# Moving the division by the softmax sums from the token stages into the attention stages

## The chip, the core and the metric

The kernel runs on one core of one Trainium2 chip. The metric is the device time of one execution in microseconds (us). PE is the matrix engine, DVE the vector engine, ACT the scalar engine, POOL is GpSimd, and SP the engine whose queue issues nearly all transfers.

## The reference

The input is 16 sequences of 1024 tokens with 256 channels, all float32. Two attentions and two feed-forward layers follow each other, each on layer-normalised input with a residual:

```python
x = x + attn_a(layernorm(x), W_qkv, W_out)     # 16 heads of 16 channels, causal
x = x + ffn(layernorm(x), kernel, bias, a, b)  # x @ int4(kernel) + bias + (x @ a) @ b
x = x + attn_b(layernorm(x), Wq, Wk, Wv, Wo)   # RoPE, 4 key/value heads for 16, no mask
x = x + ffn(layernorm(x), kernel, bias, a, b)
# attention: softmax(q k^T * scale) v, heads joined, times the output weights
```

## The kernel before

Six stages run one after the other, each a block of its own with five instruction streams that meet at a barrier: the weights; the projections of layer a (`project_phase`, "t1"); attention a (`attention_phase`, causal); a token stage ("t2"), `residual_phase` with `project`; attention b; and a second token stage without `project` ("t3").

**Attention.** The 16 heads of a sequence are four groups of `G = 4` heads, so each attention goes through 64 groups. One group has one window. In it PE computes transposed scores (L1270), ACT takes their exponentials (L1363), in attention a POOL zeroes the later keys of the diagonal tiles (`affine_select`, L1206), and PE multiplies values by these (L1288). The value operand `v_ones` has 16 value columns and 16 columns of ones for each head, so the 128 rows of `out_tile` (L1346) hold for each head 16 rows of unnormalised output and 16 rows of the softmax sum. Beside this PE computes plain scores of the groups to come (L1257), whose row maxima DVE takes (`maxima`, L1409 and L1415): in the window of group g DVE goes through the second half of the units of group g+1 and the first half of those of g+2. `join_maxima` comes at unit 1, POOL splits the result in `split_maxima` (L1215 to L1222), and `turn_maxima` comes at unit `TURN_AFTER`; SP places the maxima with eight transfers (`place_max`, L1144), without which PE can't begin the next window. SP then loads operands of the next sequence (L1122 to L1131) and stores all 128 rows of `out_tile` (L1150).

**Token stages.** A tile is 512 tokens; there are 32. `rounds` goes through 32 + STAGES - 1 steps, and in a step every engine works on several tiles, each in another stage. In `residual_phase` the stages are RECIP (load the sums, DVE reciprocals L920, their store), DIVIDE (a read back that spreads each reciprocal over its head's 16 rows, `spread_recip` L652, and the POOL product L880), ATTEND (PE times the output weights, L727; DVE adds x and takes the statistics, L941 to L935; ACT normalises, L820), FFN, and in t2 the projections and RoPE of layer b. Each engine's order is the order of the calls in its `body`. The POOL product of tile t has a wait of its own beside the one for its data:

```python
def divide(t, r, k):
    wait(pool, offset_ready["a"], t)
    pool.wait_ge(wide_loaded[k % 2], 16 * EC * (2 * r + k // 2 + 1))
    nc.gpsimd.tensor_tensor(att[k][:, :, :], att[k][:, :, :], recip_wide[k][:, :, :], ALU.mult)\
        .then_inc(att_ready, 1)
```

`offset_ready["a"]` reaches t when DVE has finished the statistics of tile t-1. `out_projection` of tile t on PE waits for `att_ready` and for `x1_ready` of tile t-1.

## Time and profile before

| | us |
|---|---|
| median of 3 runs | 5321.63 |
| lowest and highest run | 5316.67, 5322.38 |
| the profiled execution, its own time | 5321.78 |
| its span in the trace | 5320.1 |

| stage | from | to |
|---|---|---|
| attention a (to the last copy of its output) | about 330 | 1960.5 |
| token stage t2 (from its first transfer) | 1964.4 | about 2500 |
| attention b (from its first transfer to its last copy) | 2501.9 | 4944.4 |
| token stage t3 (from its first transfer) | 4948.2 | 5320.1 |

Times in the trace count from the start of the span. A row of the timeline gives start, duration, engine, line, operation and tiles; the bracket at its end is how long the engine had been idle, and what ended that. A row of the windows gives each engine's busy time in a stretch, then PE's granted clock (1.00 is 2.4 GHz), the mean busy share of the 16 DMA engines, and GB/s.

### The profile page before, as it was taken

How to read it: one execution, taken by the hardware profiler on the slowest of the kernel's cores; microseconds unless marked ns; L12 is line 12 of the kernel's file. 1: busy time of each engine (PE TensorE's matmuls, PEld its weight loads, DVE VectorE, ACT ScalarE, POOL GpSimd, SP SyncE). 2: the span in 40 equal slices, each digit the busy share in tenths (PEclk: the TensorE clock that was granted, in tenths of full speed). 3: DMA queues.
4: the chain of work that ended last, by engine and by line, in shares of the span. 5: the costliest groups of instructions: out<-in, count | busy, mean ns of one | idle time of the engine just before them, and what ended most of it. 6: DMA issues, size and time to landing. Idle time of an engine off the chain costs nothing. (4 is left out here: it accounts for less than half of the span.)

```text
span 5320.1 us, 125582 instructions
## 1 busy us (share of the span) xinstructions
PE 4826.4 (91%) x46168; PEld 1762.4 (33%) x46168; DVE 4719.9 (89%) x9072; ACT 4199.1 (79%) x8044; POOL 1248.4 (23%) x2879
## 2 busy tenths in 40 slices
PE   7978898888888969997899999999999999999587
PEld 4632222222222226774122222222222222222466
DVE  7879999999999948998999999999999999997244
ACT  3538888888888865664699999999999999999333
POOL 0004444344344436776000000000000000000244
PEclk8979999999999989998899999999999999999899
DMA  5742222222222226664011101111110111110465
GB/s 174 244 141 66 70 62 68 68 62 73 62 65 71 62 61 202 200 200 116 23 31 36 37 29 37 29 37 33 33 38 29 37 30 36 38 29 23 144 211 172
DMA packets 364375, 422.41 MB, mean 79 GB/s; under 512 B 113456, under 2 KB 258384, under 8 KB 363760
## 3 DMA queue, kind: packets, MB, share of 16 engines
q1 hardware_dynamic: 363760, 414.38, 26.6%
q8 instruction: 365, 5.98, 0.5%
q14 instruction: 250, 2.05, 0.1%
HBM read 233.73 MB, written 178.26 MB: 77 GB/s over the span
## 5 line engine op out<-in xcount | busy, mean ns | idle before, releaser
L1415 DVE TENSOR_REDUCE b_bank_max<-b_scores 128x2 f32<-128x1024 f32 x2048 | 2339.1, 1218 | 38.8 <-PE b_scores L1257 38.6
L1363 ACT ACTIVATE b_probs<-b_scores_t 128x512 f32<-128x512 f32 x4096 | 2226.7, 597 | 164.0 <-PE b_scores_t L1270 79.3
L1363 ACT ACTIVATE a_probs<-a_scores_t 128x512 f32<-128x512 f32 (+1 forms) x2560 | 1284.1, 555 | 292.4 <-PE a_scores_t L1270 266.8
L1288 PE MATMUL b_out_acc<-b_probs,b_v_ones 128*32 128x256 f32 x16384 | 1309.2, 391 | 45.8 <-issue 24.1
L1409 DVE CUSTOM_DVE_ANT_0 a_added<-a_scores,hide 128x128 bf16<-128x128 f32 (+3 forms) x2048 | 910.1, 487 | 92.8 <-PE a_scores L1257 72.8
L1257 PE MATMUL b_scores<-b_k_ops,b_q_ops 48*128 48x512 f16 x4096 | 793.1, 384 | 44.4 <-DVE b_bank_max L1415 26.1
L1270 PE MATMUL b_scores_t<-b_q_ops,b_k_ops 50*128 50x512 f16 x4096 | 801.0, 387 | 17.0 <-ACT b_probs L1363 14.2
L1288 PE MATMUL a_out_acc<-a_probs,a_v_ones 128*32 128x256 f32 (+1 forms) x10240 | 763.5, 370 | 2.1 <-ACT a_out_tile L1346 2.1
L1206 POOL TENSOR_SCALAR_AFFINE_SELECT a_probs<-a_probs 128x128 f32<-128x128 f32 x2048 | 556.6, 292 | 607.7 <-ACT a_probs L1363 598.1
L1257 PE MATMUL a_scores<-a_k_ops,a_q_ops 48*128 48x512 f16 (+3 forms) x3072 | 521.0, 336 | 129.8 <-DVE a_bank_max L1415 55.1
L1415 DVE TENSOR_REDUCE a_bank_max<-a_scores 128x2 f32<-128x1024 f32 x512 | 624.4, 1219 | 10.7 <-PE a_scores L1257 1.9
L1288 PEld LDWEIGHTS b_out_acc<-b_probs,b_v_ones 128*32 128x32 f32 x16384 | 324.6, 108 | 911.6 <-issue 496.8
L1270 PE MATMUL a_scores_t<-a_q_ops,a_k_ops 50*128 50x512 f16 (+3 forms) x3072 | 468.9, 329 | 64.8 <-ACT a_probs L1363 45.3
L1270 PEld LDWEIGHTS b_scores_t<-b_q_ops,b_k_ops 50*128 50x128 f16 x4096 | 198.9, 93 | 903.3 <-ACT b_probs L1363 867.4
L1195 POOL COPY b_v_ones<-b_v_in 128x128 f32<-128x128 f32 x64 | 18.5, 290 | 1388.1 <-DMA b_v_in<-v_b 1275.1
L1257 PEld LDWEIGHTS a_scores<-a_k_ops,a_q_ops 48*128 48x128 f16 x3072 | 150.7, 93 | 534.8 <-DVE a_bank_max L1415 140.3
L1288 PEld LDWEIGHTS a_out_acc<-a_probs,a_v_ones 128*32 128x32 f32 x10240 | 203.5, 108 | 347.1 <-issue 272.1
L1270 PEld LDWEIGHTS a_scores_t<-a_q_ops,a_k_ops 50*128 50x128 f16 x3072 | 136.4, 93 | 309.8 <-ACT a_probs L1363 249.5
L880 POOL TENSOR_TENSOR t_att<-t_att,t_recip_wide 128x1024 f32<-128x1024 f32 x64 | 161.6, 2525 | 320.9 <-DVE t_offset_a L935 210.2
L1215 POOL TENSOR_SCALAR b_row_shift<-b_row_max 128x32 f32<-128x32 f32 x64 | 18.4, 288 | 915.5 <-DVE b_row_max L1392 915.5
L727 PE MATMUL t_y_ffn<-w_ffn,t_flip_f 128*128 128x256 f32 x1024 | 231.6, 379 | 1.3 <-DVE t_x L955 1.3
L1257 PEld LDWEIGHTS b_scores<-b_k_ops,b_q_ops 48*128 48x128 f16 x4096 | 205.8, 96 | 69.6 <-DVE b_bank_max L1415 50.0
(159 smaller groups left out, 4045.4 us busy)
## 6 DMA issues: line engine op xcount, KB each, us to landing
t_x_tile<-in_x SPq DMA_DIRECT2D x64, 512.0 KB, 4.2
attended_a<-a_out_tile SPq DMA_DIRECT2D x64, 512.0 KB, 3.8
attended_b<-b_out_tile SPq DMA_DIRECT2D x64, 512.0 KB, 2.7
a_q_ops<-q_parts_a SPq DMA_DIRECT2D x384, 64.0 KB, 2.7
a_k_ops<-k_parts_a SPq DMA_DIRECT2D x384, 64.0 KB, 2.8
b_q_ops<-q_parts_b SPq DMA_DIRECT2D x384, 64.0 KB, 2.2
q_parts_a<-t_part SPq DMA_DIRECT2D x128, 128.0 KB, 3.4
k_parts_a<-t_part SPq DMA_DIRECT2D x128, 128.0 KB, 2.7
```

The source lines that it names most:

```text
L727: mm = nc.tensor.matmul(dst[:, s, :], lhs[:, c, s * P:(s + 1) * P], rhs[:, c, :], start=(c == 0 and not begun), stop=(c == EC - 1), skip_g ...
L880: nc.gpsimd.tensor_tensor(att[k][:, :, :], att[k][:, :, :], recip_wide[k][:, :, :], ALU.mult)\
L1195: nc.gpsimd.tensor_copy(v_ones[g][:, :, :, 0:D], v_in[g][:, :, :, :]).then_inc(v_ready, 1)
L1206: nc.gpsimd.affine_select(out=diagonal, in_=diagonal, compare_op=ALU.is_ge, fill=0.0, base=0, pattern=[[1, P]], channel_multiplier=-1).the ...
L1215: nc.gpsimd.tensor_scalar(row_shift[:, :], row_max[g % 2][:, :, :, :].rearrange("p s j i -> p (s j i)"), 1.0 / SHIFT, None, ALU.mult).then ...
L1257: mm = nc.tensor.matmul(scores[(g * U + n) % SM][:, side, 0:hi - lo], q_ops[g][rows, jj, P * i:P * (i + 1)], k_ops[g][rows, jj % KP, lo:hi ...
L1270: mm = nc.tensor.matmul(scores_t[(G * NB * g + first + side) % ST][:, at:at + hi - lo], k_ops[g][rows, jj % KP, P * i:P * (i + 1)], q_ops[ ...
L1288: mm = nc.tensor.matmul(out_acc[32 * j:32 * j + 32, to:to + queries], v_ones[g][:, i, j % KH, :], probs[(g * NB + n) % NB_BUF][:, j, at:at ...
L1363: nc.scalar.activation(probs[(g * NB + n) % NB_BUF][:, j, 0:WIDTH[n]], scores_t[(G * NB * g + x) % ST][:, 0:WIDTH[n]], ACT.Exp, scale=unsc ...
L1409: ins = nc.vector.tensor_tensor_reduce(added[2 * (n % SM) + side][:, 0:hi - lo], bank[:, side, 0:hi - lo], const["hide"][:, BANK - (hi - l ...
L1415: ins = nc.vector.tensor_reduce(dst, bank[:, :, 0:hi - lo], AX.X, ALU.max)
```

## The change

The token stages lose RECIP and DIVIDE: no sums, no reciprocals, no spreading, no POOL product. `attended` now holds finished rows, 256 for a sequence, so one transfer loads a tile of it; `load` is called two tiles ahead of ATTEND, and PE waits for `loaded` itself. Each attention gets four `out_tile` buffers and does for each group: four small transfers of its sum rows (`load_sums`), one DVE reciprocal of 128x32, a store and a spreading read (`spread_recip`), one POOL product of 128x1024 (`divide`), and four stores of 16 rows each.

```diff
-    RECIP, DIVIDE, ATTEND, FFN = range(4)
+    ATTEND, FFN = range(2)
+    AHEAD = 2
...
-                    for c in range(EC):
-                        src = attended[bass.ds((b * NG + 2 * c) * P, 2 * P), cols]
-                        sp.dma_start(att[k][:, c, :], src.rearrange("(h r) t -> h r t", r=32)[:, 0:D, :])\
-                            .then_inc(loaded[k % 2], 16)
+                    sp.dma_start(att[k][:, :, :], attended[bass.ds(b * E, E), half * BANK:(half + 1) * BANK]
+                                 .rearrange("(c p) t -> p c t", p=P)).then_inc(loaded[k], 16)
...
                 def out_projection(t, r, k):
-                    pe.wait_ge(att_ready, t + 1)
+                    pe.wait_ge(loaded[k], 2 * 16 * (r + 1))
                     wait(pe, x1_ready, t)
...
+    RECIP_AFTER = U // 4
+    RECIPS = 1
...
+                def load_sums(group):
+                    out = out_tile[group % NG]
                     sp.wait_ge(out_copied, HALVES * (group + 1) + 1)
+                    wait(sp, recip_ready, RECIPS * group)
+                    for j in range(G):
+                        row = 2 * D * j + D
+                        sp.dma_start(sums[32 * j:32 * j + 32, :],
+                                     out[row:row + 1, :].rearrange("o (a c) -> o a c", c=32)).then_inc(sums_loaded, 16)
+                def spread_recip(group):
+                    rows = recip_scr[bass.ds(group * G, G), :]
+                    sp.wait_ge(recip_ready, RECIPS * (group + 1))
+                    sp.dma_start(rows.rearrange("j (a c) -> (j a) c", c=32), recip[:, :]).then_inc(recip_stored, 16)
+                    wait(sp, divided, group)
+                    sp.wait_ge(recip_stored, 16 * (group + 1))
+                    sp.dma_start(recip_wide[:, :],
+                                 rows.rearrange("j (o t) -> j o t", o=1).broadcast_to([G, 2 * D, T]))\
+                        .then_inc(wide_loaded, 16)
...
+                        if group >= 2:
+                            store(group - 2)
+                        if group >= 1:
+                            spread_recip(group - 1)
                         if not last:
...
-                        store(b, g)
+                        load_sums(group)
...
+                store(BATCH * NG - 2)
+                spread_recip(BATCH * NG - 1)
+                store(BATCH * NG - 1)
...
+                def divide(group):
+                    out = out_tile[group % NG]
+                    pool.wait_ge(wide_loaded, 16 * (group + 1))
+                    nc.gpsimd.tensor_tensor(out[:, :], out[:, :], recip_wide[:, :], ALU.mult).then_inc(divided, 1)
...
                         split_maxima(b + (g + 1) // NG, (g + 1) % NG)
+                    if group >= 2:
+                        divide(group - 2)
                     hide_later_keys(b, g, range(NB // 2, NB))
...
+                def reciprocals(group):
+                    dve.wait_ge(sums_loaded, 16 * G * (group + 1))
+                    wait(dve, recip_stored, 16 * group)
+                    nc.vector.reciprocal(recip[:, :], sums[:, :]).then_inc(recip_ready, 1)
...
+                        if group >= 3 and n == RECIP_AFTER:
+                            reciprocals(group - 3)
```

Two semaphores are merged into others of the same engine, which moves no instruction. PE has the same rows in the same order in both kernels; the other queues are as follows.

SP in attention a, between the maxima of one window and the first operands of the next sequence, before:

```order
L1150 DMA attended_a<-a_out_tile 128x1024 [waits a_out_copied]
L1144 DMA a_q_ops<-a_max_turned 2x16x32 [waits a_max_ready]
L1144 DMA a_q_ops<-a_max_turned 2x16x32 x7
L1122 DMA a_q_ops<-q_parts_a 16x2x1024 [waits a_scores_t_ready]
L1128 DMA a_k_ops<-k_parts_a 16x2x1024
```

and after:

```order
L1102 DMA a_q_ops<-a_max_turned 2x16x32 [waits a_max_ready]
L1102 DMA a_q_ops<-a_max_turned 2x16x32 x7
L1134 DMA attended_a<-a_out_tile 16x1024 [waits a_divided]
L1134 DMA attended_a<-a_out_tile 16x1024 x3
L1120 DMA recip_a<-a_recip 128x32 [waits a_recip_ready]
L1124 DMA a_recip_wide<-recip_a 128x1x1024 [waits a_divided,a_recip_stored]
L1080 DMA a_q_ops<-q_parts_a 16x2x1024 [waits a_scores_t_ready]
L1086 DMA a_k_ops<-k_parts_a 16x2x1024
```

The stores of `attended_a`, one store of `recip_a` and one spreading read now stand ahead of the twelve operand loads, each with its wait.

DVE in attention a, from the turned maxima on, after the change (before, the row RECIPROCAL is absent):

```order
L1387 STREAM_TRANSPOSE a_max_turned<-a_max_parts 128x64 [waits a_max_split]
L1426 TENSOR_REDUCE a_bank_max<-a_scores 128x2 [waits a_scores_ready]
L1420 ISA a_added,a_bank_max<-a_scores,hide 128x128 [waits a_scores_ready]
L1420 ISA a_bank_max 128x1
L1420 ISA a_added,a_bank_max<-a_scores,hide 128x128
L1420 ISA a_bank_max 128x1
L1402 RECIPROCAL a_recip<-a_sums 128x32 [waits a_sums_loaded,a_recip_stored]
L1426 TENSOR_REDUCE a_bank_max<-a_scores 128x2 [waits a_scores_ready]
L1420 ISA a_added,a_bank_max<-a_scores,hide 128x256 [waits a_scores_ready]
```

The reciprocal stands between two units of the maxima.

POOL in attention a, between the first and the second half of the diagonal tiles, after the change (before, the last row is absent):

```order
L1185 COPY a_v_ones<-a_v_in 128x32x16 [waits a_v_loaded3,a_probs_free]
L1205 TENSOR_SCALAR a_row_shift<-a_row_max 128x32 [waits a_max_found]
L1210 CAST a_max_parts<-a_row_shift 128x32 [waits a_max_step,a_max_ready]
L1212 TENSOR_TENSOR a_max_parts<-a_row_shift,a_max_parts 128x32 [waits a_max_step]
L1220 TENSOR_TENSOR a_out_tile<-a_out_tile,a_recip_wide 128x1024 [waits a_wide_loaded]
```

The product of the group two windows back follows the split of the maxima.

POOL in t3, before:

```order
L886 TENSOR_TENSOR t_x_bias<-t_x_3,w_bias 128x1024 [waits t3_x2_ready,t3_x1_ready]
L880 TENSOR_TENSOR t_att<-t_att,t_recip_wide 128x1024 [waits t3_wide_loaded1,t3_offset_ready_a]
L886 TENSOR_TENSOR t_x_bias<-t_x_0,w_bias 128x1024 [waits t3_x2_ready,t3_x1_ready]
L880 TENSOR_TENSOR t_att<-t_att,t_recip_wide 128x1024 [waits t3_wide_loaded0,t3_offset_ready_a]
L886 TENSOR_TENSOR t_x_bias<-t_x_1,w_bias 128x1024 [waits t3_x2_ready,t3_x1_ready]
L880 TENSOR_TENSOR t_att<-t_att,t_recip_wide 128x1024 [waits t3_wide_loaded1,t3_offset_ready_a]
```

and after:

```order
L848 TENSOR_TENSOR t_x_bias<-t_x_3,w_bias 128x1024 [waits t3_x2_ready,t3_x1_ready]
L848 TENSOR_TENSOR t_x_bias<-t_x_0,w_bias 128x1024 [waits t3_x2_ready,t3_x1_ready]
L848 TENSOR_TENSOR t_x_bias<-t_x_1,w_bias 128x1024 [waits t3_x2_ready,t3_x1_ready]
L848 TENSOR_TENSOR t_x_bias<-t_x_2,w_bias 128x1024 [waits t3_x2_ready,t3_x1_ready]
L848 TENSOR_TENSOR t_x_bias<-t_x_3,w_bias 128x1024 [waits t3_x2_ready,t3_x1_ready]
```

Every second row, the product of a tile, is gone with its wait for `t3_offset_ready_a`.

## Rows read from the trace of the kernel before

**Rows 1.** The page's first part: busy us (share), instructions
```profile
PE 4826.4 (91%) x46168; PEld 1762.4 (33%) x46168; DVE 4719.9 (89%) x9072; ACT 4199.1 (79%) x8044; POOL 1248.4 (23%) x2879
```

**Rows 2.** Windows: us, busy per engine, granted clock, DMA share, GB/s
```profile
1000.00:1372.00 372.00, 333.85 (x3850) 103.08 (x3850) 350.99 (x1115) 312.03 (x632) 150.76 (x540) 1.00 0.24 66
5150.00:5200.00 50.00, 40.00 (x201) 33.90 (x200) 25.13 (x64) 16.92 (x30) 23.31 (x10) 1.00 0.70 210
```

**Rows 3.** Timeline, one tile of the last stage (start us, us, engine, line)
```profile
5263.37 2.35 POOL L880 TENSOR_TENSOR t_att<-t_att,t_recip_wide 128x1024 f32<-128x1024 f32 x1 [5.39 <-DVE t_offset_a L935]
5265.77 3.72 PE L727 MATMUL t_y_att<-w_out_b,t_att 128*128 128x256 f32 x16 [2.00 <-POOL t_att L880]
5269.33 1.04 PE L720 MATMUL t_flipped<-ident,t_norm_a 128*128 128x128 f32 x8
5270.20 3.62 PE L727 MATMUL t_y_ffn<-w_ffn,t_flip_f 128*128 128x256 f32 x16
5273.42 2.35 POOL L880 TENSOR_TENSOR t_att<-t_att,t_recip_wide 128x1024 f32<-128x1024 f32 x1 [5.39 <-DVE t_offset_a L935]
```

**Rows 4.** Timeline, last stage, PE: first and last tile's product with the output weights
```profile
4973.04 6.21 PE L727 MATMUL t_y_att<-w_out_b,t_att 128*128 128x256 f32 x16 [28.73 <-POOL t_att L880]
...
5295.93 3.72 PE L727 MATMUL t_y_att<-w_out_b,t_att 128*128 128x256 f32 x16 [2.00 <-POOL t_att L880]
```

**Rows 5.** Timeline, middle stage, PE: the same product in three late tiles
```profile
2420.36 3.62 PE L727 MATMUL t_y_att<-w_outT,t_att 128*128 128x256 f32 x16
...
2435.19 3.62 PE L727 MATMUL t_y_att<-w_outT,t_att 128*128 128x256 f32 x16
...
2449.97 3.40 PE L727 MATMUL t_y_att<-w_outT,t_att 128*128 128x256 f32 x15
```

**Rows 6.** Timeline, from attention b's last copy to the last stage's first product
```profile
4944.38 0.58 ACT L1346 COPY b_out_tile<-b_out_acc 128x512 f32<-128x512 f32 x1 [1.24 <-PE b_out_acc L1288]
...
4948.24 0.58 SPq L624 DMA_DIRECT2D t_sums<-attended_b  x1
...
4957.26 0.55 DVE L920 RECIPROCAL t_recip<-t_sums 128x64 f32<-128x64 f32 x1 [66.94 <-DMA t_x_tile<-x_mid]
...
4970.65 2.34 POOL L880 TENSOR_TENSOR t_att<-t_att,t_recip_wide 128x1024 f32<-128x1024 f32 x1 [80.60 <-DMA t_recip_wide<-recip_b]
```

**Rows 7.** DMA tenths, 40 slices of 4948:4975; issues: KB, us to landing
```profile
DMA  0023388799540000213334579985555421424558
...
b_v_in<-v_b SPq DMA_DIRECT2D x64, 64.0 KB, 1.9
...
recip_a<-t_recip SPq DMA_DIRECT2D x32, 32.0 KB, 2.2
```

**Rows 8.** Line 920, the reciprocals (ns min/median/max)
```profile
L920 DVE RECIPROCAL t_recip<-t_sums x64: 541/553/555, 1972.7 to 5275.1; 128x64 f32<-128x64 f32 x64
```

**Rows 9.** Timeline, attention a: POOL, PE and DVE around 1015 us
```profile
1012.50 0.24 POOL L1222 TENSOR_TENSOR a_max_parts<-a_row_shift,a_max_parts 128x32 f16<-128x32 f32 x1
1016.59 0.29 POOL L1206 TENSOR_SCALAR_AFFINE_SELECT a_probs<-a_probs 128x128 f32<-128x128 f32 x1 [3.85 <-ACT a_probs L1363]
...
1016.10 0.39 PE L1257 MATMUL a_scores<-a_k_ops,a_q_ops 48*128 48x512 f16 x2 [0.38 <-DVE a_bank_max L1415]
1017.99 0.39 PE L1257 MATMUL a_scores<-a_k_ops,a_q_ops 48*128 48x512 f16 x2
...
1016.53 1.23 DVE L1415 TENSOR_REDUCE a_bank_max<-a_scores 128x2 f32<-128x1024 f32 x1
1020.11 0.56 DVE L1409 CUSTOM_DVE_ANT_0 a_added<-a_scores,hide 128x384 bf16<-128x384 f32 x1 [0.46 <-PE a_scores L1257]
```

**Rows 10.** A GpSimd product of the middle stage; DVE's addition of x, all tiles
```profile
2206.89 2.76 POOL L880 TENSOR_TENSOR t_att<-t_att,t_recip_wide 128x1024 f32<-128x1024 f32 x1
...
L941 DVE TENSOR_TENSOR t_x<-t_y_att,t_x_tile x64: 1206/1225/1226, 1995.8 to 5299.7; 128x1024 f32<-128x1024 f32 x64
```

**Rows 11.** Waits, attention b, 3000 to 3370 (us, times, longest)
```profile
DVE b_bank_max L1415 <- PE b_scores L1257: 4.7, 15, 0.4
```

More of the change, by code:

```diff
@@ L570, in residual_phase @@
         x_tile = four("x_tile", [P, SUB, E])
-        sums, recip = four("sums", [P, BANK // 8]), four("recip", [P, BANK // 8])
-        att, recip_wide = four("att", [P, EC, BANK]), four("recip_wide", [P, EC, BANK])
+        att = four("att", [P, EC, BANK])
         x1, x2 = four("x1_", [P, SUB, E]), two("x2_", [P, SUB, E])
@@ L585, in residual_phase @@
         y_ffn = ps("y_ffn", [P, SUB, E])
-        loaded, recip_stored, wide_loaded, x2_stored = sems("loaded"), sem("recip_stored"), sems("wide_loaded"), sems("x2_stored")
-        recip_ready, att_ready, y_att_ready = sem("recip_ready"), sem("att_ready"), sem("y_att_ready")
+        loaded, x2_stored = [sem(f"loaded{k}") for k in range(4)], sems("x2_stored")
+        y_att_ready = sem("y_att_ready")
         x1_ready, x2_ready = sem("x1_ready"), sem("x2_ready")
@@ L591, in residual_phase @@
         std_ready = {m: sem(f"std_ready_{m}") for m in norms}
-        rstd_done = {m: sem(f"rstd_done_{m}") for m in norms}
         offset_ready = {m: sem(f"offset_ready_{m}") for m in norms}
@@ L619, in load @@
                     b, half, row = rows_of(t, r, k)
-                    cols = slice(half * BANK, (half + 1) * BANK)
-                    wait(sp, recip_ready, t - 1)
-                    apart(sp, const["spare"])
-                    rows = attended[bass.ds(b * NG * P, NG * P), cols]
-                    sp.dma_start(sums[k][:, :], rows.rearrange("(h r) (c t) -> h r c t", r=32, c=8)[:, D, :, :])\
-                        .then_inc(loaded[k % 2], 16)
                     wait(sp, y_att_ready, t - 3)
                     apart(sp, const["spare"])
-                    for c in range(EC):
-                        src = attended[bass.ds((b * NG + 2 * c) * P, 2 * P), cols]
-                        sp.dma_start(att[k][:, c, :], src.rearrange("(h r) t -> h r t", r=32)[:, 0:D, :])\
-                            .then_inc(loaded[k % 2], 16)
+                    sp.dma_start(att[k][:, :, :], attended[bass.ds(b * E, E), half * BANK:(half + 1) * BANK]
+                                 .rearrange("(c p) t -> p c t", p=P)).then_inc(loaded[k], 16)
                     wait(sp, x1_ready, t - 3)
@@ L679, in store_v @@
                         .then_inc(v_stored, 16)
-                load(0, 0, 0)
+                for t in range(AHEAD):
+                    load(t, t // 4, t % 4)
                 def body(i, n, u):
-                    ahead, recips = tile_at(i, n, u, RECIP - 1), tile_at(i, n, u, RECIP)
+                    ahead = tile_at(i, n, u, ATTEND - AHEAD)
                     multiply, rotate = tile_at(i, n, u, MULTIPLY), tile_at(i, n, u, ROTATE)
-                    if recips:
-                        store_recip(*recips)
                     if ahead:
                         load(*ahead)
-                    if recips:
-                        spread_recip(*recips)
                     if project and rotate:
@@ L916, in _ @@
             def _(dve):
-                def reciprocals(t, r, k):
-                    dve.wait_ge(loaded[k % 2], 16 * (EC + 2) * (2 * r + k // 2 + 1))
-                    wait(dve, recip_stored, 16 * (t - 3))
-                    nc.vector.reciprocal(recip[k][:, :], sums[k][:, :]).then_inc(recip_ready, 1)
                 def spread_of(m, src, t, r, k):
@@ L1087, in attention_phase @@
         probs = [sb(f"probs{k}", [P, G, BANK]) for k in range(NB_BUF)]
-        out_tile = [sb(f"out_tile{k}", [P, T]) for k in range(2)]
+        out_tile = [sb(f"out_tile{k}", [P, T]) for k in range(NG)]
+        sums, recip_wide = sb("sums", [P, T // 32]), sb("recip_wide", [P, T])
+        recip = sb("recip", [P, T // 32])
         bank_max = [sb(f"bank_max{k}", [P, 2, 2, PAIRS, NT]) for k in range(2)]
@@ L1158, in batch_row @@
                             place_max(b + 1, 0)
+                        if group >= 2:
+                            store(group - 2)
+                        if group >= 1:
+                            spread_recip(group - 1)
                         if not last:
[L1160 removed]
+                            sp.wait_ge(scores_t_ready, NB * G * (group + 1))
                             apart(sp, const["spare"])
                             load(b + 1, g)
[L1163 removed]
+                            sp.wait_ge(v_ready, group + 1)
                             apart(sp, const["spare"])
                             load_v(b + 1, g)
[L1166 to L1169 removed]
+                        load_sums(group)
                 for g in range(NG):
@@ L1245, in _ @@
                     window(BATCH - 1, g, True)
+                divide(BATCH * NG - 2)
+                divide(BATCH * NG - 1)
             @block.tensor
@@ L1344, in copy_out @@
                     if h == 0:
-                        act.wait_ge(out_stored[g % 2], 16 * (b * NG // 2 + g // 2 + 1))
-                    nc.scalar.copy(out_tile[g % 2][:, h * BANK:(h + 1) * BANK], out_acc[:, :]).then_inc(out_copied, 1)
+                        wait(act, out_stored[g % 2], 16 * G * (group // 2 - 1))
+                    nc.scalar.copy(out_tile[g][:, h * BANK:(h + 1) * BANK], out_acc[:, :]).then_inc(out_copied, 1)
                 def window(b, g, before):
@@ L1427, in _ @@
                 turn_maxima(BATCH - 1, NG - 1)
+                for group in range(BATCH * NG - 3, BATCH * NG):
+                    reciprocals(group)
 def build(nc, x, qkvT, outT, q_b, k_b, v_b, out_b, ffn, bias, lora_aT, lora_b, cos_q, sin_q, cos_k, sin_k, out):
```

84 lines of the change are left out of this document (32 added, 52 removed).

## The prediction

> **What bounds the kernel now.** I read the page's busy times first, then the windows, then the timeline of each stage, because the division leaves two stages and enters two others. The page shows PE busy for 91% of the span, DVE for 89%, POOL for 23% [rows 1]. Such shares say nothing about one stage, so the windows come next [rows 2]. In attention a, DVE is busy 351 of 372 us and PE 334; in the last token stage t3 PE is busy 40 of 50 us and DVE half the time, while the DMA engines are at 0.70. So t3 is bound by no engine, and a chain of waits must set its pace.
>
> The timeline of one tile shows the chain [rows 3]. The GpSimd product starts at 5263.37 and takes 2.35 us. PE's product with the output weights starts behind it at 5265.77, after 2.00 us of idleness that POOL ended. DVE then adds x and takes the statistics, and when the offset is done, the next GpSimd product starts at 5273.42, after 5.39 us of idleness that the offset ended. The distance is 10.05 us: product, PE, DVE statistics, product. From the first tile's PE product (4973.04) to the last one's (5295.93) are 31 tiles in 322.9 us [rows 4], 10.42 each, since the first ones are slower.
>
> In t2 the same product follows at 14.83 us (2420.36 to 2435.19), and at 14.78 (2435.19 to 2449.97) where the last reciprocal had already been made [rows 5]. No idle mark stands at these rows: PE works without a gap, and t2 is bound by PE.
>
> **Part 1: t3 loses the product and its wait.** Without the product PE's order alone remains: the output product, eight transposes, the FFN product. From the rows, the first takes 3.56 us up to the transposes (5265.77 to 5269.33), the transposes 0.87 up to the FFN product (5270.20), and the FFN product, which has the same 16 matmuls of 128x256, again 3.56: together 7.99 us [rows 3]. The output product of tile t+1 waits for the sum x1 of tile t, which is ready some 5 us after that tile's start, and the norm that the transposes need is from the tile before; neither is late at 7.99. DVE has about 5.2 us of work for a tile (half of [rows 2]'s 10), and POOL keeps 2.35. So 31 x 7.99 = 247.7 instead of 322.9: **-75.2 us**. PE is at 1.00 of its clock where it works gaplessly (attention a, [rows 2]), and I expect that here. The transfers shrink from some 2.1 to 1.5 MB a tile; 211 GB/s in [rows 2] times 10.05 is 2.1 MB, and 1.5 MB in 7.99 us is 190 GB/s, less than now, so the loads two ahead arrive.
>
> **Part 2: t2.** PE stays the bound. Only the 0.05 us between the two distances of [rows 5] goes: 32 x 0.05 = **-1.6 us**. The product and the reciprocal lie beside PE and give nothing.
>
> **Part 3: the two transitions.** At the head of t3, the first transfer is issued at 4948.24, everything of tile 0 has landed at 4957.26, the product starts at 4970.65, and PE at 4973.04 [rows 4, 6]. Now PE can start with the landing, less 0.7 us for the sums' transfer, at 8.3 us instead of 24.8: -16.5 us. But the last group's division now stands at the end of the attention. After the last copy (4944.38) today 3.9 us pass to the next stage. In the new chain follow: the copy 0.6; four small transfers issued at some 0.4 each, and landing 1.9 after the last [rows 7]: 3.6; the reciprocal 0.5; its store 2.2 [rows 7]; the spreading read; the product 2.35 [rows 3]; four stores, 3.5; the barrier 0.6. The read needs a price. Today's reads are of eight rows each, and while they run, behind the loads of the next tile (4966 to 4970) the DMA engines stand at 5, 5, 5, 5, 4, 2 tenths [rows 7]: half of the 16 work. These slices hold 2.6 x 0.675 us x 16 = 28 engine-us for 512 KB. The new read spreads four rows, and if its engines go with its rows, four engines need 7 us, with 1.5 for latency 8.5. The sum is 21.7 instead of 3.9, +17.8, so each transition costs 1.3, the two **+2.6 us**. With all 16 engines the read would take 3.3 us and the two transitions together would bring 8 us.
>
> The Trainium skill (DMA: Bandwidth & Descriptors, section "Why a DMA increments its semaphore by 16 and not by 1") says that a transfer uses the largest number of engines, up to 16, that divides the slowest dimension on both sides: four here. It speaks against this change's form of the read, and the tenths above agree with it for eight. By it the sum stays as I have it; without it, at 16 engines, it would be 5243.
>
> **Part 4: attention a.** Three engines get work. ACT gets none, and no longer waits for a store.
> DVE gets one reciprocal of 128x32 in a window. Only 128x64 is in the trace, 0.553 us [rows 8]. It can't be under half of that or over the whole; I take 0.35, since a fixed part stays. It stands at unit 6. There DVE's reduction starts at 1016.53 and ends 1.23 later, at 1017.76; PE issues the unit that reuses the buffer at 1017.99, with no idle mark [rows 9]. So 0.23 us are free, and 0.12 reach PE. The rest dies at 1020.11, where DVE waits for PE. 61 windows: **+7 us**; with the whole 0.55 on the path it would be +34, with 0.28 about +3.
> POOL gets a product of 2.35 us, 2.76 where DVE slows it [rows 10]. It starts behind the split (1012.50 + 0.24) and ends at 1015.5 at the latest; the next diagonal tile comes at 1016.59, where POOL had waited for ACT [rows 9]. It hides, by 1.1 us.
> Does the product slow DVE? DVE's addition of x, from PSUM and one SBUF tile, took 1206 to 1226 ns in all 64 tiles, half of them beside POOL's work of t2 [rows 10]. DVE's maxima read PSUM and at most one SBUF operand too, so I take nothing; a DVE that stood still beside each product would be the bound, 2.35 us a window.
> SP gets some 7 us of issues and one wait for a landing ahead of twelve operand loads. These are for the next sequence, three windows later. The nearest to need is the value operand: by my count of issues at 0.4 us and a landing of about 2 it comes some 3 us later, and POOL needs it only ahead of the next window's split. The maxima are placed before the new transfers, so PE's next window isn't delayed.
>
> **Part 5: attention b.** In ten windows DVE waited 4.7 us for PE, 0.47 each, and no PE wait for DVE is in that view [rows 11]. A reciprocal of 0.35 fits: **0**. With 0.55 it would be 64 x 0.08 = 5. POOL is nearly idle there.
>
> **Sum:** -75.2 - 1.6 + 2.6 + 7 = -67.2. The profiled execution took 5321.8 (span 5320.1), and its median neighbour 5321.6, so both are the same basis: **5254 us**.
>
> **The rivals.**
> *DVE pays in full.* The waits around the reciprocal, and the time to fill and empty, make it 0.45 us, all on the path in both attentions: (61 + 64) x 0.45 = +56 instead of +7. For it speaks that DVE is busiest of all there; against, the waits of [rows 9, 11]. 5303 us.
> *t3 doesn't reach PE's pace.* A late load or the chain through DVE keeps it at 9 us: 31 x 1 = +31. For it speaks the DMA share of 0.70; against, that the bytes fall. 5285 us.
> *Slower than before: the product stands before the diagonal tiles.* If it starts late in attention a (its spread reciprocals or the value operand land late on a queue that now waits for a landing), ACT's exponentials are masked, and released to PE, only after it. With all 2.76 us in 61 windows: +168, so 5422 us. Against it stand the 1.1 us of cover and the spread one window ahead. It decides from (67 / 61) = 1.1 us a window on the path.
> *The change doesn't do what it says*: PE's output product in t3 would still be released late, by SP's loads behind its own waits for stores. Then the gain of part 1 is below 20 us: 5310 or more.
>
> **How the numbers follow.** The forecast 0.68; DVE in full 0.11; t3 at 9 us 0.13; the slow product 0.04; no effect 0.02; the last 0.02 for a gain beyond the range. 0.2% (10.6 us) is about what a measurement of this kernel tells from no change. Only the slow product is slower by more: 0.04; within 0.2%: 0.02 (5310 or near), faster 0.94. The range: below, no DVE cost (-7), and all 16 engines in the read (-11), so 5236; above it takes in the t3 rival and a little of the DVE one, 5290.
>
> **What would show it.** Right: PE's output products in t3 at 7.9 to 8.0 us, with PE busy for nearly all of the stage at clock 1.00; t2 at 14.8; the windows of attention a 0.1 us longer, those of b as long as now; about 21 us from each attention's last copy to the next stage's first transfer, with a spreading read at 4 of 16 engines; the product of 2.4 to 2.8 us between split and diagonal tiles. Wrong: PE waiting in t3 for a load; diagonal tiles released by POOL itself; windows longer by over 0.5 us in attention a or 0.3 in b; or a change in a stage that I hold untouched.

## The result, and the profile after

The changed kernel is slower, on the other side of the forecast.

| | before | after |
|---|---|---|
| median, us (4 runs each, side by side) | 5322.01 | 5369.44 |
| lowest and highest run | 5316.67, 5324.19 | 5362.57, 5370.92 |
| profiled execution: own time, span | 5321.78, 5320.1 | 5362.57, 5360.8 |
| ratio after / before, 95% interval | | 1.0088 [1.0071, 1.0106] |

The last copies of the attentions and the first transfers of the stages cut both spans into six pieces. The last column is e1_spread16 of the next section: the changed kernel with its spreading read cut into four.

| piece, difference to before in us | predicted | after | e1_spread16 |
|---|---|---|---|
| attention a, to its last copy (before 1960.5) | +7 | **+135.2** | +4.3 |
| from there to the first transfer of t2 (3.9) | +17.8 | +17.2 | +14.0 |
| t2, to the first transfer of b (537.5) | -18.1 | -25.6 | -25.1 |
| attention b, to its last copy (2442.5) | 0 | -1.2 | -2.1 |
| from there to the first transfer of t3 (3.9) | +17.8 | +17.3 | +13.9 |
| t3 (371.9) | -91.7 | -102.2 | -103.1 |
| sum | -67.2 | +40.7 | -98.1 |

So five pieces came out as forecast or better, by 20 us together. Attention a lost 128 us more than forecast, and that turns the sign: the sum is off by 108.

**t3 and the windows.** The windows of the changed kernel, which answer to [rows 2]:

```profile
1000.00:1372.00 372.00, 316.77 (x3520) 94.95 (x3512) 324.85 (x1029) 286.13 (x578) 167.67 (x505) 0.96 0.39 71
5150.00:5200.00 50.00, 50.00 (x258) 44.34 (x257) 28.52 (x73) 22.21 (x40) 15.81 (x7) 1.00 0.67 198
```

In t3 PE is now busy for the whole stretch (before 40 of 50 us). In attention a PE, DVE and ACT all do less in the same 372 us: DVE fell from 351 to 325. An engine that had become the bound would be busier, not idler; so it is a wait. The DMA engines' share rose from 0.24 to 0.39 while the rate only went from 66 to 71 GB/s. The share alone doesn't name the cause: e1_spread16 also has 0.39 there, at 78 GB/s, and loses nothing. The timeline of PE in t3, which answers to [rows 3, 4]:

```profile
5096.97 3.35 PE L696 MATMUL t_y_att<-w_out_b,t_att 128*128 128x256 f32 x7 [27.06 <-DMA t_x_tile<-x_mid]
...
5118.93 3.62 PE L696 MATMUL t_y_att<-w_out_b,t_att 128*128 128x256 f32 x16
5122.38 1.04 PE L689 MATMUL t_flipped<-ident,t_norm_a 128*128 128x128 f32 x8
5123.25 3.62 PE L696 MATMUL t_y_ffn<-w_ffn,t_flip_f 128*128 128x256 f32 x16
...
5336.84 3.62 PE L696 MATMUL t_y_att<-w_out_b,t_att 128*128 128x256 f32 x16
```

No row of the middle tile has an idle mark. Its three parts take 3.45 + 0.87 + 3.46 = 7.78 us, and first to last product are 31 tiles in 239.9 us, 7.74 each.

**A transition.** Timeline from the last copy of attention b to the first transfer of t3 (start, duration, engine, line), against [rows 6]; and under it the tenths of the DMA engines in 40 slices of 5077:5091 with the GB/s of each slice:

```profile
5069.97 0.58 ACT L1348 COPY b_out_tile<-b_out_acc 128x512 f32<-128x512 f32 x1 [1.24 <-PE b_out_acc L1290]
...
5070.65 2.42 SPq L1112 DMA_DIRECT2D b_sums<-b_out_tile  x4
...
5077.10 0.58 SPq L1124 DMA_DIRECT2D b_recip_wide<-recip_b  x1
...
5084.74 2.34 POOL L1220 TENSOR_TENSOR b_out_tile<-b_out_tile,b_recip_wide 128x1024 f32<-128x1024 f32 x1 [30.55 <-DMA b_recip_wide<-recip_b]
...
5091.15 0.38 SPq L621 DMA_DIRECT2D t_att<-attended_b  x1
```
```profile
DMA  0000312222222222222000000000000829568000
GB/s 0 0 0 0 70 59 105 105 94 105 105 117 94 105 105 117 94 105 82 35 0 0 0 0 0 0 0 0 0 0 0 129 59 176 117 129 140 0 0 0
```

Here the spreading read runs alone: two tenths of the engines, some 4 of 16 (4/16 = 0.25), and 7.6 us from its issue to the product that waited for it. I had worked out 7 + 1.5.

**Attention a.** The value operand's tile, first in the changed kernel and then in the one before: who ended POOL's idle time ahead of the copy (us, times), and the time from issue to landing.

```profile
  DMA a_v_in<-v_a: 417.7, 52
  PE a_out_acc L1290: 97.8, 12
DMA to landing us min/median/max: 2.6/9.1/11.8
```
```profile
  DMA a_v_in<-v_a: 68.5, 51
  PE a_out_acc L1288: 2.5, 5
DMA to landing us min/median/max: 2.7/3.1/4.8
```

The value operand lands 6 us later after its issue than before. What that does is seen in one window of the changed kernel, SP, POOL, DVE, PE and ACT by time (the row maxima are joined in the row of `a_row_max`, and their split begins with `a_row_shift`):

```profile
1101.46 0.58 SPq L1124 DMA_DIRECT2D a_recip_wide<-recip_a  x1
...
1107.80 0.35 SPq L1089 DMA_DIRECT2D a_v_in<-v_a  x1
...
1113.47 0.17 DVE L1394 TENSOR_TENSOR a_row_max<-a_bank_max 128x16 f32<-128x16 f32 x1
...
1118.82 0.61 POOL L1185 COPY a_v_ones<-a_v_in 128x512 f32<-128x512 f32 x1 [10.75 <-DMA a_v_in<-v_a]
1119.39 0.29 POOL L1205 TENSOR_SCALAR a_row_shift<-a_row_max 128x32 f32<-128x32 f32 x1
...
1120.45 0.24 DVE L1387 STREAM_TRANSPOSE a_max_turned<-a_max_parts 128x64 f16<-128x64 f16 x1 [3.56 <-POOL a_max_parts L1212]
...
1121.86 0.61 PE L1259 MATMUL a_scores<-a_k_ops,a_q_ops 48*128 48x512 f16 x2 [4.03 <-DVE a_bank_max L1426]
...
1124.06 1.08 ACT L1365 ACTIVATE a_probs<-a_scores_t 128x512 f32<-128x512 f32 x2 [5.04 <-PE a_scores_t L1272]
```

The spreading read is issued 6.3 us ahead of the value operand. DVE has joined the row maxima at 1113.47, but POOL stands before its copy of the value operand until 1118.82, and the split of the maxima is the next thing in POOL's order. DVE waits for the split with its turn, PE with the scores for DVE's banks, and the next window's exponentials for the placed maxima. The same place before the change:

```profile
1111.04 0.29 POOL L1215 TENSOR_SCALAR a_row_shift<-a_row_max 128x32 f32<-128x32 f32 x1 [4.83 <-DVE a_row_max L1392]
...
1131.42 0.61 POOL L1195 COPY a_v_ones<-a_v_in 128x512 f32<-128x512 f32 x1 [1.44 <-DMA a_v_in<-v_a]
1135.75 0.29 POOL L1215 TENSOR_SCALAR a_row_shift<-a_row_max 128x32 f32<-128x32 f32 x1 [3.72 <-DVE a_row_max L1392]
```

POOL was ready 3.7 to 4.8 us before DVE, and 4.7 at the median of all 64 windows. That was the value operand's slack, and it is used up: in 56 of the 64 windows POOL no longer waits for DVE. Windows (from one join of the maxima to the next) were 24.79 us in the mean before and are 26.97, from 24.3 to 30.7. Over the 63 distances that is 137 us, the loss of the first row of the table. PE's granted clock is 0.96 in this stretch in place of 1.00; what part of the loss that carries isn't separated. DVE's waits for PE in a stretch of attention b, ten windows, against [rows 11]:

```profile
DVE b_bank_max L1426 <- PE b_scores L1259: 1.5, 6, 0.3
```

There 4.7 us became 1.5: the reciprocals filled DVE's slack, and the window stayed.

### The profile page after: what moved, and what is told of

Its sections match the earlier page's. It is cut to its first block and busy times, and to the rows that moved or that the text cites. A ratio compares the mean times of both kernels' runs of the same rounds, so it can differ in the third digit from the quotient of the medians.

```text
span 5360.8 us, 126764 instructions
## 1 busy us (share of the span) xinstructions
PE 4864.5 (91%) x46136; PEld 1762.9 (33%) x46168; DVE 4707.8 (88%) x9136; ACT 4197.9 (78%) x8044; POOL 1376.5 (26%) x2943
## 5 line engine op out<-in xcount | busy, mean ns | idle before, releaser
L1290 PE MATMUL a_out_acc<-a_probs,a_v_ones 128*32 128x256 f32 (+1 forms) x10240 | 797.0, 384 | 2.4 <-ACT a_out_tile L1348 2.4
L1259 PE MATMUL a_scores<-a_k_ops,a_q_ops 48*128 48x512 f16 (+3 forms) x3072 | 537.9, 347 | 207.1 <-DVE a_bank_max L1426 134.8
L1272 PE MATMUL a_scores_t<-a_q_ops,a_k_ops 50*128 50x512 f16 (+3 forms) x3072 | 483.8, 339 | 62.2 <-ACT a_probs L1365 42.9
L895 DVE TENSOR_TENSOR t_x<-t_y_att,t_x_tile 128x1024 f32<-128x1024 f32 x64 | 78.4, 1225 | 161.1 <-PE t_y_att L696 161.1
```

Of the source, the lines that this page charges most:

```text
L895: nc.vector.tensor_tensor(x1[k][:, :, :], y_att[:, :, :], x_tile[k][:, :, :], ALU.add)\
L1259: mm = nc.tensor.matmul(scores[(g * U + n) % SM][:, side, 0:hi - lo], q_ops[g][rows, jj, P * i:P * (i + 1)], k_ops[g][rows, jj % KP, lo:hi ...
L1272: mm = nc.tensor.matmul(scores_t[(G * NB * g + first + side) % ST][:, at:at + hi - lo], k_ops[g][rows, jj % KP, P * i:P * (i + 1)], q_ops[ ...
L1290: mm = nc.tensor.matmul(out_acc[32 * j:32 * j + 32, to:to + queries], v_ones[g][:, i, j % KH, :], probs[(g * NB + n) % NB_BUF][:, j, at:at ...
```

## The experiments

Theory: the whole loss is the spreading read of four rows, which lies on four DMA engines and holds up what is queued behind it; the value operand lands late, and POOL's order hands that on to the maxima. Rivals: the product or the reciprocal in attention a; the order of the queue; the number of transfers. For each run below, the kernel before was timed beside it on the same chip (medians 5321.3 to 5323.6). "Window" is the mean window of attention a in us; the landing is in us from issue.

| run | us (range) | ratio to before [95%] | window | value operand lands, median / max |
|---|---|---|---|---|
| e1_spread16 | 5224.6 (5222.2 to 5225.5) | 0.9816 [0.9799, 0.9832] | 24.83 | 3.2 / 4.7 |
| e2_copy_last | 5243.5 (5240.7 to 5247.8) | 0.985 [0.9833, 0.9866] | 25.04 | 9.3 / 11.8 |
| e3_loads_first | 5295.1 (5293.4 to 5304.2) | 0.9953 [0.9936, 0.9969] | 25.88 | 3.0 / 4.4 |
| e4_before_nowait | 5312.8 (5307.5 to 5318.0) | 0.998 [0.997, 0.9989] | | |
| e5_both | 5222.7 (5221.3 to 5225.9) | 0.9816 [0.98, 0.9832] | 24.80 | 3.1 / 4.7 |
| e6_three_recips | 5245.9 (5244.9 to 5247.4) | 0.9858 [0.9842, 0.9875] | 25.12 | 3.2 / 4.9 |
| e7_two_products | 5225.9 (5225.2 to 5227.8) | 0.9821 [0.9805, 0.9838] | 24.80 | 3.1 / 4.8 |
| e8_ahead1 | 5247.0 (5245.5 to 5250.7) | 0.9862 [0.9846, 0.9878] | 24.80 | 3.2 / 4.7 |
| e9_read4_alone | 5325.0 (5320.0 to 5333.5) | 1.0002 [0.9992, 1.0011] | 24.87 | 7.5 / 10.1 |
| e10_read16_alone | 5322.4 (5321.0 to 5326.3) | 1.0 [0.999, 1.0009] | 24.81 | 3.1 / 4.6 |
| e11_loads_first16 | 5223.3 (5221.8 to 5226.4) | 0.9816 [0.98, 0.9833] | 24.82 | 3.0 / 4.9 |
| e12_read4_later | 5420.6 (5401.9 to 5440.9) | 1.0192 [1.0158, 1.0226] | 26.21 | 9.4 / 12.1 |
| e13_read4_at_v | 5350.7 (5338.0 to 5358.4) | 1.005 [1.0032, 1.0068] | 25.25 | 8.8 / 10.5 |

**e1: the read in another form.**

```diff
-sp.dma_start(recip_wide[:, :], rows.rearrange("j (o t) -> j o t", o=1).broadcast_to([G, 2 * D, T]))
+for j in range(G):
+    sp.dma_start(recip_wide[2 * D * j:2 * D * (j + 1), :], recip_scr[bass.ds(group * G + j, 1), :].broadcast_to([2 * D, T]))
```

> The change, with the spreading read cut into four, one for each head, each from one row into 32 partitions. Theory Q (queue): in attention a the one read of four rows keeps a quarter of the DMA engines busy for some 7 us, the value operand behind it lands at 9.2 instead of 3.1 us, and POOL's copy of it holds up the split of the maxima, then DVE, the placed maxima and PE's next window. Cut into four it should use all engines: the value operand lands in 3.5 to 5 us, the windows of attention a are back at 24.7 to 25.0 us instead of 27.1, each transition is some 5 us shorter, 5225 to 5245 us in all. Theory P (product): the GpSimd product between the split and the diagonal tiles costs the time: only the transitions gain, 5355 to 5365 us. Theory S (SP): the issues and the wait ahead of the operand loads cost the time; three more issues make it worse, 5365 to 5400 us.

The same bytes in four transfers whose outer dimension is 32: 145 us faster than the change, and 99 faster than before. The landing is back at 3.2 us and the window at 24.83. Each transition shortens to 17.9 us.

**e2: POOL's order.** In `window` the call `place_v` becomes the last step of the window, behind the masking of the second half of the diagonal tiles.

> The change, with POOL's copy of the value operand moved behind the second half of the diagonal tiles in each window; the transfers stay as they are. Theory Q: the operand still lands at some 9 us, but nothing waits for it: windows of attention a at 24.7 to 25.1 us, 5230 to 5250 us in all. Theory P: no gain, 5365 to 5375 us, as the product stays where it was. Theory S, in the form that late query and key loads hold PE up directly: no gain, 5365 to 5375 us.

The value operand lands as late as ever (9.3 us), yet 126 of the 145 us are back. So the late landing costs because the split of the maxima stands behind the copy; the loss needs both.

**e3: the queue's order.** In `batch_row`, `store` and `spread_recip` move behind `load` and `load_v`.

> The change, with SP's operand loads of the next sequence put ahead of the stores and the spreading read; the read still goes from four rows. Theories Q and S: the value operand lands in 3 to 4 us again and is issued 7 us earlier, windows of attention a at 24.7 to 25.1 us, 5232 to 5250 us. Theory P: 5365 to 5375 us. A landing that stays above 6 us would say that the operand is held by another transfer than the spreading read.

A miss: the value operand is punctual, and still 25.88 us a window. Two other waits took its place. First POOL's timeline of e3, then a row each of DVE, PE and ACT behind it:

```profile
1090.70 2.36 POOL L1220 TENSOR_TENSOR a_out_tile<-a_out_tile,a_recip_wide 128x1024 f32<-128x1024 f32 x1 [3.86 <-DMA a_recip_wide<-recip_a]
1093.01 1.04 POOL L1196 TENSOR_SCALAR_AFFINE_SELECT a_probs<-a_probs 128x128 f32<-128x128 f32 x4
```
```profile
1091.42 0.35 DVE L1402 RECIPROCAL a_recip<-a_sums 128x32 f32<-128x32 f32 x1 [0.86 <-DMA a_sums<-a_out_tile]
...
1092.90 0.39 PE L1259 MATMUL a_scores<-a_k_ops,a_q_ops 48*128 48x512 f16 x2 [0.75 <-DVE a_bank_max L1426]
...
1093.62 2.98 ACT L1365 ACTIVATE a_probs<-a_scores_t 128x512 f32<-128x512 f32 x6 [1.02 <-PE a_scores_t L1272]
```

The spreading read, issued at 1082.10, now lands 8.6 us later; the product waits for it, and four masked tiles come at once behind the product. That is the place that my slower rival named. But DVE's reciprocal waits too, for sums that are queued behind the read, and PE and ACT wait behind DVE. Over attention a DVE waited 92 us for the sums, in e11 (below) 36: 56 us more, where the windows grew by 67. The tiles come 6.2 us behind the split at the median, and in e7 (below) 4.7 us cost nothing. So most of e3's loss can go through the reciprocal; the two waits weren't separated, and no run shows that the late product cost anything.

**e11: the same order with e1's read.**

> e3_loads_first (operand loads ahead of the stores and of the spreading read) with the spreading read cut as in e1_spread16. e3's trace shows the spread reciprocals landing 8.5 us after their issue, GpSimd's product waiting for them 3.4 to 4.8 us ahead of the diagonal tiles, and VectorE's reciprocal waiting for the sums, up to 1.9 us, whose reads stand behind the spreading read. Theory (both waits come from the read on few engines, not from the order): the order no longer matters, 5220 to 5232 us, first window 24.8 to 24.9 us. Rival (the loads in front of the spreading read hold it up by themselves): product and tiles still late, 5240 to 5290 us.

5223.3: with the read cut into four the order of the queue doesn't matter, and both of e3's waits are nearly gone.

**e4: before, without the product's wait for the offset** (in t3 alone: `if project:` ahead of the wait in `divide`).

> The kernel before, where only in t3 the POOL product no longer waits for the statistics of the tile before. If that wait alone set the pace of t3, PE takes over at some 7.8 to 8 us a tile instead of 10.05, and the kernel before becomes 65 to 80 us faster, 5242 to 5257 us, with the division left where it was. If the division's own work (the product beside the bias addition on POOL, 4.7 us a tile, the reciprocal and the 0.6 MB more of transfers a tile) holds t3 too, the tile stays at 9 us or more and the gain is under 35 us, 5287 us or more.

Only 11 us. In a stretch of 250 us of t3 POOL's product now waits for another thing; the waits (us, times, longest) of e4:

```profile
POOL t_att L881 <- DMA t_recip_wide<-recip_b: 108.2, 25, 6.2
DVE t_recip L921 <- DMA t_x_tile<-x_mid: 90.5, 24, 4.9
```

The reciprocal now waits for its tile's loads, and the queue issues the next tile's loads only behind that reciprocal's store: the loads of x are issued at 5208.70, the reciprocal starts at 5214.67, its store is issued at 5215.31, and the next loads of x at 5218.01. That loop takes 9.3 us here and 10.3 a tile in the mean of the stretch, where a tile took 10.4 before. So, by the timeline, a second bound stood just behind the first; no run takes it away alone. My chain of part 1 (product, PE, statistics, product) was right about what ended last, and wrong as the only one.

**e5: e1 and e2 together.**

> The changed kernel with both repairs: the spreading read cut into four reads of one head each, and the GpSimd copy of the value operand moved behind the second half of the diagonal tiles. Theory (the value operand's late landing is the whole loss of the first attention): with the landing back at some 3 us the copy's place no longer matters, so 5220 to 5228 us, the first attention's window 24.8 us, no gain over e1_spread16 (5224.6). Rival (the copy's place holds something of its own, since the copy still waited 60 us in twelve windows with e1's landing): up to 10 us less, 5212 to 5220. Rival 2 (a copy behind the diagonal tiles comes late for the products that read the value operand): 5235 or more.

The two medians, 5222.7 and 5224.6, don't differ by more than their runs scatter. e1, e5 and e11 are the best versions measured.

**e6 and e7: more DVE or POOL work on top of e1.** e6 makes two more reciprocals of the same sums into unused tiles; e7 makes a second product behind the first.

> e1_spread16 with two more VectorE reciprocals of the same 128x32 sums in every attention group (into tiles that nobody reads), some 0.70 us more VectorE work a window, in both attentions. Theory (VectorE does not set the first attention's window, and has some 0.1 us a window left in the second): the first attention stays within 0.1 us a window (+0 to +6 us), the second grows by up to 0.6 us a window (+15 to +38 us); 5240 to 5270 us. Rival (VectorE is the bound of the first attention's window, and a reciprocal is paid in full): +0.7 us in each of 128 windows, about +90 us, 5310. Rival 2 (slack in both): 5225 to 5232.

> e1_spread16 with the GpSimd product of every attention group done twice (the second, into the tile of spread reciprocals, after the first), some 2.5 us more GpSimd work a window, ahead of the second half of the diagonal tiles in the first attention. Theory (one product is covered: the first of these tiles comes 0.6 us after the product's end, so a second product stands some 1.9 us in its way, and the short waits behind it, some 1.5 us in all, take back a part): the first attention grows by 0.4 to 1.9 us a window, +25 to +120 us, the second by nothing; 5250 to 5345 us. Rival (the tiles are not on the path that sets the window): 5223 to 5232.

```profile
1126.02 0.56 DVE L1404 RECIPROCAL a_recip_more<-a_sums 128x32 f32<-128x32 f32 x2
1126.50 0.29 DVE L1405 RECIPROCAL a_recip<-a_sums 128x32 f32<-128x32 f32 x1
```
```profile
1114.13 2.36 POOL L1223 TENSOR_TENSOR a_recip_wide<-a_out_tile,a_recip_wide 128x1024 f32<-128x1024 f32 x1
1116.44 1.03 POOL L1197 TENSOR_SCALAR_AFFINE_SELECT a_probs<-a_probs 128x128 f32<-128x128 f32 x4
```

e6 (first fence, DVE): the three take 0.77 us from start to end (1126.02 to 1126.79) in place of 0.35, so 0.42 more, where I had said 0.70. Attention a pays 0.29 us a window for it, attention b 5.5 us in all (0.09 a window). I had it the other way round: b still has room, a has not. That the total, 5245.9, fell within my 5240 to 5270 is luck. One reciprocal costs at most 0.04 us a window in a (24.80 to 24.83 in e1, e5, e7 and e8 against 24.79), three cost 0.33; so DVE's slack there lies between one and three. e7 (second fence, POOL): nothing, although four masked tiles now come at once, 4.75 us behind the first product's start (1111.69), where in e1 the first came 3.0 us behind it (1115.06 to 1118.06). So a second product of 2.36 us is covered as well, where I had counted 1.1 us of cover in the prediction; the rival was right.

**e8: loads one tile ahead** (`AHEAD = 1`).

> e1_spread16 with the token stages loading their outputs and rows one tile ahead in place of two (AHEAD = 1). Theory (a tile takes 7.8 us in the last stage and its transfers land in 4 to 5.4 us at the median, so one tile ahead is enough nearly everywhere): the last stage's tile stays 7.78 us, 5222 to 5235 us. Rival (the load stands behind the stores of the tile before on the queue, or the landing's longest, 10.7 us, comes often): the product waits for the transfer each time, up to 2 us a tile, +64 us, 5290.

t3 takes 293.7 us in place of 268.8, so the second tile ahead is worth 25 us there. The landing is 5.4 us at the median and a tile 7.8, but PE waits for the transfer at tile after tile. PE's timeline of e8:

```profile
5124.37 3.72 PE L696 MATMUL t_y_att<-w_out_b,t_att 128*128 128x256 f32 x16 [0.38 <-DMA t_x_tile<-x_mid]
...
5132.99 3.72 PE L696 MATMUL t_y_att<-w_out_b,t_att 128*128 128x256 f32 x16 [0.58 <-DMA t_x_tile<-x_mid]
```

**e9, e10, e12, e13: the read alone, in the kernel before.** In attention a one more transfer a group reads four rows 32 times over, 512 KB, into a tile that nobody uses (the form of e9, without its wait for the read before it):

```diff
+def read_spread(n):
+    rows = v_scr[bass.ds(n * P, 2 * G), :].rearrange("(j r) x -> j (r x)", r=2)
+    sp.dma_start(spread_in[:, :], rows.rearrange("j (o t) -> j o t", o=1).broadcast_to([G, 2 * D, T]))
...
```

In e9 and e10 it stands behind `place_max`, ahead of the queue's wait for the transposed scores; in e12 behind that wait; in e13 directly ahead of `load_v`. e10 has it as four transfers, as in e1.

> The kernel before, and in the first attention one more transfer a group, where the change puts its spreading read (behind the turned maxima, ahead of the next operands): 4 rows of 4 KB of the value scratch, each read 32 times over into a 128x1024 tile that nobody uses, 512 KB as one transfer. No reciprocal, no product, no changed stores. Theory (that transfer alone makes the value operand late, and this is the first attention's whole loss): the value operand lands 9 us after its issue at the median, the window grows by 1.6 to 2.3 us, 64 of them: 5322 + 100 to 150 = 5420 to 5475 us. Rival (the loss needs the sixteen-row stores, the reciprocal or the product as well): below 5380 us.

> As e9_read4_alone, with the same 512 KB cut into four transfers whose outer dimension is the 32 repeats of one row. Theory (it is on how few DMA engines the transfer lies, not its bytes): the value operand lands in 3 to 3.5 us at the median and the window stays within 0.1 us: 5320 to 5332 us. Rival (the bytes, or one more transfer ahead in the queue, do it): 5380 us or more.

> e9_read4_alone with the 512 KB read of 4 rows put behind the wait of the queue for the transposed scores, directly ahead of the twelve operand loads, so that it is issued 6.2 us ahead of the value operand (as the change does: 6.3 us) in place of 9.2 us (e9). In e9 the value operand landed in 7.5 us at the median and GpSimd still reached the maxima of the join 1.6 us before VectorE had them. Theory (the loss is how far the landing of the value operand exceeds a slack of 4.8 us on GpSimd, and it lands when the few engines of the read are done, some 8.7 us behind its issue, and a copy of its own): the landing rises to 9 to 11 us, the copy comes 1 to 3.5 us behind the join, the window grows by 0.5 to 2 us, 5340 to 5430 us. Rival (a read on few engines costs nothing alone wherever it stands; the loss needs the stores and the reads of the sums around it): 5318 to 5330 us.

> e9_read4_alone with the read put directly ahead of the load of the value operand, behind the twelve operand loads (0.6 us between the two issues). Theory: the value operand, behind all of the read on its engines, lands some 10.5 to 12 us after its issue, which is 1.5 to 4 us more than the slack allows; the window grows by 2 to 4 us, 5400 to 5550 us, and more than in e12_read4_later. Rival: 5318 to 5330 us.

e9 fell against my theory: no cost, though the landing rose to 7.5 us. POOL's timeline, first e9, then e12:

```profile
1112.91 0.61 POOL L1207 COPY a_v_ones<-a_v_in 128x512 f32<-128x512 f32 x1 [3.61 <-DMA a_v_in<-v_a]
1115.08 0.29 POOL L1227 TENSOR_SCALAR a_row_shift<-a_row_max 128x32 f32<-128x32 f32 x1 [1.55 <-DVE a_row_max L1404]
```
```profile
1117.87 0.61 POOL L1207 COPY a_v_ones<-a_v_in 128x512 f32<-128x512 f32 x1 [6.78 <-DMA a_v_in<-v_a]
1118.44 0.29 POOL L1227 TENSOR_SCALAR a_row_shift<-a_row_max 128x32 f32<-128x32 f32 x1
```

In e9 POOL's mark for DVE is still there, 1.55 us in this window. Over all 64 windows its median is 0.24 us and 20 have none, where before the median was 4.7 and none was without; so the late landing uses the slack up and hardly goes beyond it. e12 moves the same read nearer to the value operand (issues 6.4 us apart at the median, as in the change, in place of 8.7). The landing rises by another 2 us to 9.4, the mark is gone, and the kernel is 99 us slower than the one before it: nothing of the reciprocal, the product or the stores is in it. e13, right ahead of the value operand, costs 29 us, less than e12 and less than I expected. Its operand loads stand ahead of the read and land in 2.7 us (median), in e12 in 5.0; the value operand, with fewer transfers queued between, lands in 8.8.

So the cost rises with the landing: 7.5 us nothing, 8.8 us 29, 9.4 us 99. It isn't simply what exceeds the slack. The means of attention a, from DVE's join of the maxima to POOL's split, beside the window:

| | before | e9 | e13 | e12 | after |
|---|---|---|---|---|---|
| split behind the join, us | 0.38 | 0.74 | 2.27 | 2.83 | 3.22 |
| window, us | 24.79 | 24.87 | 25.25 | 26.21 | 26.97 |

The first 1.9 us of a late split cost 0.46 us a window, and the next 0.95 cost 1.72 more. Why it gets steeper isn't shown; in e12 and the change the operand loads are late as well, and PE's granted clock from 1000 to 1372 is 0.97 and 0.96, in e13 1.00. The change (26.97) differs from e12 (26.21) in that its value operand is also issued later after the first transfer of the placed maxima, 15.4 us (1092.42 to 1107.80) against 13.3 (1095.44 to 1108.77), since the queue first issues stores and waits for the reciprocals' store. It has the reciprocal and the product too, which cost next to nothing in e1. That part wasn't tried alone.

## Why the prediction was wrong

**Part 4, the value operand: the step that failed.** It said that the operand "comes some 3 us later, and POOL needs it only ahead of the next window's split". The need was named rightly. Its time was worked out from issues and "a landing of about 2", and that landing was the error: it was taken over from a queue without the read in it, where this operand had landed in 3.1 us. Measured are 9.1 us. Worse, part 3 had already given the read four engines for 7 us; I used that for the transition, where the read runs alone, and not for attention a, where each such read stands 6 us ahead of the value operand. And no slack was read off for it: POOL's wait for DVE, 4.7 us at the median, was in the trace before. Against it stand 2.5 us of later issue and 6.0 of later landing, 3.8 us too much; measured, the split came 2.8 us later and the window grew by 2.2. The later issue alone costs nothing: in e1 the operand is issued 4.1 us later than before (16.9 against 12.9 us behind the first transfer of the placed maxima), lands in 3.2 us, and the windows stay.

**The slower rival** had the right words in its bracket ("the value operand land late on a queue that now waits for a landing") and the right size: 1.1 us a window to turn the sign, 2.2 measured. Its place was wrong: it let the delay act through the product ahead of the diagonal tiles. In the change that product waited for its read 14.7 us in all 64 groups together, 12.5 of them once, and e2, which leaves the read and the product as they are, gives nearly all of the loss back by the split's order alone. The queue's wait for a landing, which it blamed, is in e1 too and costs nothing. A chance of 0.04 was far too low, when I had just priced the read at 7 us of its engines in a window of 24.8.

**Part 4, the rest.** The reciprocal takes 0.348 us and adds at most 0.04 us a window (2.6 us; I had 7); the product takes 2.35 us, at no cost, and DVE isn't slowed by it (its reductions of 128x1024 take 1.19 us at the median beside the product and 1.22 elsewhere): right, with cover larger than I read (e7).

**Part 1** had the right mechanism. The tile is 7.78 us in place of 7.99, since I took 3.56 us for products that take 3.46 when gapless; 31 tiles gave -83.0 in place of -75.2. PE at clock 1.00 and without gaps, the loads in time, as forecast; e8 shows that the two tiles ahead are needed for it. e4 shows that without the wait alone, and with the division left in place, only 11 us come back. Two readings were slightly off, with no weight in the sum: [rows 2] give DVE 5.05 us a tile, not 5.2, and 210 GB/s, not 211.

**Part 2.** t2 is PE's, 14.78 us a tile. Besides the head 6.6 us came back, where 1.6 were forecast; the distances of the output products show 5.8 of them at one of the first tiles, 20.60 us before (2029.51 to 2050.11) and 14.78 now (2163.00 to 2177.78).

**Part 3.** The transitions took 21.1 us (21.7 forecast; its terms as written add up to 21.85), with the read at two tenths of the engines, as worked out for four; the heads took 5.8 us in place of 8.3.

**Part 5.** Attention b didn't change, as forecast.

## What to carry to other kernels

A transfer's cost here wasn't its bytes but on how few engines it lay, and for how long: before one is put into a queue, count its outer dimension, and write a broadcast so that the repeats are the outer dimension (four reads of one row, not one of four; that was worth 145 us in e1). For every transfer queued behind a new one, read its slack off the trace, which is the idle mark of the consumer's next step (4.7 us here), and compare it with the new issue and landing. A delay within that slack cost nothing (e1, and all but nothing in e9); beyond it the cost began low and rose steeply (e13, e12, the change). And an order in which an engine waits for a far-off operand ahead of the step that sets the pace (the copy ahead of the split) is a lever of its own: e2 gave back 126 us without touching a transfer.

## What the runs showed of the hardware

- One transfer of 512 KB on some four DMA engines delayed a 256 KB transfer on the same queue: its landing went from 3.1 us to 7.5 where it was issued 8.7 us behind (e9), to 9.4 at 6.4 us behind (e12) and to 8.8 at 0.6 us behind (e13), all medians. The twelve operand loads between them went from 2.8 to 5.0 us (e12). The same 512 KB as four transfers with an outer dimension of 32 left it at 3.1 us (e10).
- The Trainium skill (DMA: Bandwidth & Descriptors, section "Why a DMA increments its semaphore by 16 and not by 1") adds that such a transfer uses the lowest-numbered engines, and that a transfer has landed only when each of its engines is done. The second agrees with the delay of the later transfers in e9 and e12, if these use all 16; no row here names the engines.
- A GpSimd product of 128x1024 beside VectorE's maxima took 2337 to 2371 ns in all 64 groups of attention a, never the 2.76 us of [rows 10], and VectorE's 128x32 reciprocal 0.35 us, two behind each other 0.56 (e6).
